# Plain fp32 products and a layer norm from PSUM in the last stage of a linear-attention block

### Which function is being tuned?

```python
xn = layernorm(x, norm_scale, norm_bias)
q, k, v = xn @ Wq + bq, xn @ Wk + bk, xn @ Wv + bv
k, v = where(mask, -inf, k), where(mask, 0, v)
q = softmax(q, over the 32 columns of a head)
k = softmax(k, over the 2048 rows)
attn = einsum('bhse,bhsd->bhed', k, v)          # 32 x 32 per head
y = einsum('bhtd,bhed->bhte', q, attn)
scale, shift = split(silu(emb) @ film_emb_W + film_emb_b)
h = layernorm(y) * (1 + scale) + shift          # with film_norm_scale, film_norm_bias
return x + silu(h) @ film_out_W + film_out_b
```

### What does the change do?

The split of softmax(q) (`eT_high`, `eT_low`) and of R (`R_hl`) is gone. `attend` multiplies `eq` and `R32` in fp32, with a single product per block, into one PSUM bank per tile. `y_low` and the addition are gone: `bn_stats` and `y_norm` read y from PSUM. PSUM of a tile is free when `y_norm` has read it, not when the addition has. TensorE's loop of the last stage is written out. The other engines keep their loops.

```diff
@@ ScalarE
-                def eT_high(i, u):
-                    need(act, y_done, n0 + i - 1)
-                    a.activation(zT_h[:, u, :, :], eq[:, i, :].rearrange("p (c t) -> p c t", c=C),
-                                 ACT.Copy).then_inc(eTh_ready, 1)
...
-                def y_low(i, u):
-                    act.wait_ge(y_done, n0 + i + 1)
-                    need(act, y_evac, n0 + i - 1)
-                    a.activation(y_lo[:, u, :].rearrange("p (k j c) -> p k j c", k=2, j=2), y_bank(u)[:, :, :, 1, :],
-                                 ACT.Copy).then_inc(yb_s, 1)
...
                 def next_zT(i):
                     act.wait_ge(t_done, n0 + TILES + i + 1)
-                    act.wait_ge(y_done, n0 + TILES - 1 + i)
...
-                pipeline(act, -3, TILES, *P4_LOOP, [(1, silu), (3, y_low), (1, s_high), (5, eT_high)],
+                pipeline(act, -3, TILES, *P4_LOOP, [(1, silu), (1, s_high)],
@@ VectorE
                     def attn_out(j):
                         dve.wait_ge(at_done, C * b + j + 1)
...
-                            op1=ALU.mult).then_inc(r32_s, 1)
-                        dve.wait_ge(r32_s, C * b + j + 1)
...
-                        v.tensor_copy(R_hl[:, j, 0, :], R32[:, j, :]).then_inc(rh_s, 1)
-                        dve.wait_ge(rh_s, C * b + j + 1)
-                        v.tensor_tensor(R_hl[:, j, 1, :], R32[:, j, :], R_hl[:, j, 0, :].bitcast(F32),
-                                        ALU.subtract).then_inc(r_ready, 1)
+                            op1=ALU.mult).then_inc(r_ready, 1)
...
                 def y_out(i, u):
-                    dve.wait_ge(yb_s, n0 + i + 1)
-                    v.tensor_tensor(y32[:, u, :].rearrange("p (k j c) -> p k j c", k=2, j=2), y_bank(u)[:, :, :, 0, :],
-                                    y_lo[:, u, :].rearrange("p (k j c) -> p k j c", k=2, j=2),
-                                    ALU.add).then_inc(y_evac, 1)
-                    dve.wait_ge(y_evac, n0 + i + 1)
-                    v.bn_stats(bst[:, u, :], y32[:, u, :])
+                    dve.wait_ge(y_done, n0 + i + 1)
+                    v.bn_stats(bst[:, u, :], PS[:, u, :])
...
-                    v.tensor_scalar(yn[:, u, :], y32[:, u, :], mv[:, u, 0:1], rstd[:, u:u + 1], ALU.subtract,
+                    v.tensor_scalar(yn[:, u, :], PS[:, u, :], mv[:, u, 0:1], rstd[:, u:u + 1], ALU.subtract,
                                     ALU.mult).then_inc(yn_ready, 1)
...
-                pipeline(dve, -3, TILES - 3, *P4_LOOP, [(-1, result), (2, y_norm), (3, y_out), (5, eT_low)],
+                pipeline(dve, -3, TILES - 3, *P4_LOOP, [(-1, result), (2, y_norm), (3, y_out)],
@@ TensorE
                 def attend(i, u):
-                    pe.wait_ge(eTl_ready, n0 + i + 1)
-                    need(pe, y_evac, n0 + i - 1)
+                    if i == 0:
+                        pe.wait_ge(te_kept, n0 + TILES)
+                    need(pe, yn_ready, n0 + i - 1)
                     for j in range(C):
...
-                        y_ps = y_bank(u)[:, j // 2, j % 2, :, :]
-                        nc.tensor.matmul(y_ps, zT_h[:, u, j, :], R_hl[:, j, :, :], start=True, stop=False)
-                        last = nc.tensor.matmul(y_ps[:, 0, :], zT_l[:, u, j, :], R_hl[:, j, 0, :], start=False,
-                                                stop=True)
+                        last = nc.tensor.matmul(y_bank(u)[:, j, :], eq[:, i, j * P:(j + 1) * P], R32[:, j, :],
+                                                start=True, stop=True)
...
-                pipeline(pe, 0, TILES - 3, *P4_LOOP, [(1, transpose_y), (3, attend), (0, project_out)])
+                for i in range(TILES - 3):
+                    transpose_y(i + 1, (i + 1) % 2)
+                    attend(i + 3, (i + 3) % 2)
+                    project_out(i, i % 2)
```

More of the change, by code:

```diff
@@ L72, in cond_block @@
         R32 = sb("attnT32", [P, C, P])
-        R_hl = sb("attnT_high_low", [P, C, 2, P], F32R)
         colbuf = sb("colbuf", [P, D])
@@ L119, in cond_block @@
         film = z32[0:2 * B, 12:14, :]
-        y32 = z32[:, 2:4, :]
         yn = z32[:, 4:6, :]
@@ L123, in cond_block @@
         xb = z32[:, 8:10, :]
-        y_lo = z32[:, 10:12, :]
         ob = z32[:, 14:16, :]
@@ L128, in y_bank @@
         def y_bank(u):
-            return PS[:, 2 * u:2 * u + 2, :].rearrange("p k (j s c) -> p k j s c", j=2, s=2)
+            return PS[:, u, :].rearrange("p (j c) -> p j c", j=C)
         x_in = [sem("x_in_0"), sem("x_in_1")]
@@ L141, in cond_block @@
         w_high, w_low = sem("w_high"), sem("w_low")
-        vec01_in, qsum_s, en_ready, yb_s = sem("vec01_in"), sem("qsum_s"), sem("softmax_q"), sem("y_low_s")
+        vec01_in, qsum_s, en_ready = sem("vec01_in"), sem("qsum_s"), sem("softmax_q")
         vecT, vec_ready, nbW_s, nbsum_s, cps_done, ckq_s, cv_s = (
@@ L155, in cond_block @@
             sem(n) for n in ("ks_ready", "ek_ready", "ekh_s", "ekl_ready", "zh_ready", "zl_ready", "acc_s", "g_done"))
-        g_blk, den_done, rden_ready, gn_ready, gt_done, gth_ready, gtl_ready, at_done, r32_s, rh_s, r_ready = (
+        g_blk, den_done, rden_ready, gn_ready, gt_done, gth_ready, gtl_ready, at_done, r_ready = (
             sem(n) for n in ("g_blk", "den_done", "rden_ready", "gn_ready", "gt_done", "gth_ready", "gtl_ready",
-                             "at_done", "r32_s", "rh_s", "r_ready"))
-        te_done, eTh_ready, eTl_ready, y_done, rq_s, y_evac, mv2_ready, ve2_s, rstd2_ready, yn_ready = (
-            sem(n) for n in ("te_done", "eTh_ready", "eTl_ready", "y_done", "rq_s", "y_evac", "mv2_ready",
+                             "at_done", "r_ready"))
+        te_done, y_done, rq_s, mv2_ready, ve2_s, rstd2_ready, yn_ready = (
+            sem(n) for n in ("te_done", "y_done", "rq_s", "mv2_ready",
                              "ve2_s", "rstd2_ready", "yn_ready"))
@@ L947, in _ @@
                 ek_split(TILES - 1, 1)
[L949 to L955, removed]
                 dve.wait_ge(den_done, b + 1)
@@ L968, in attn_out @@
                         dve.wait_ge(at_done, C * b + j + 1)
+                        if b and j == 0:
+                            dve.wait_ge(y_done, n0)
                         v.scalar_tensor_tensor(
@@ L971, in attn_out @@
                             in1=same_head[:, :, :].rearrange("p h d -> p (h d)"), op0=ALU.add,
-                            op1=ALU.mult).then_inc(r32_s, 1)
-                        dve.wait_ge(r32_s, C * b + j + 1)
-                        if b and j == 0:
-                            dve.wait_ge(y_done, n0)
-                        v.tensor_copy(R_hl[:, j, 0, :], R32[:, j, :]).then_inc(rh_s, 1)
-                        dve.wait_ge(rh_s, C * b + j + 1)
-                        v.tensor_tensor(R_hl[:, j, 1, :], R32[:, j, :], R_hl[:, j, 0, :].bitcast(F32),
-                                        ALU.subtract).then_inc(r_ready, 1)
+                            op1=ALU.mult).then_inc(r_ready, 1)
                 attn_out(C - 1)
@@ L1057, in _ @@
                     stats(b + 1, 2, 0)
-                    dve.wait_ge(eTl_ready, n0 + TILES)
+                    dve.wait_ge(y_done, n0 + TILES)
                     q_add(b + 1, 0, 0)
@@ L1287, in attend @@
                 def attend(i, u):
-                    pe.wait_ge(eTl_ready, n0 + i + 1)
-                    need(pe, y_evac, n0 + i - 1)
+                    if i == 0:
+                        pe.wait_ge(te_kept, n0 + TILES)
+                    need(pe, yn_ready, n0 + i - 1)
                     for j in range(C):
-                        if isinstance(i, int) and i < 2:
+                        if i == 0:
                             pe.wait_ge(r_ready, C * b + j + 1)
-                            if j < 2:
-                                pe.wait_ge(r32_s, C * b + (4 if i else 2))
-                        y_ps = y_bank(u)[:, j // 2, j % 2, :, :]
-                        nc.tensor.matmul(y_ps, zT_h[:, u, j, :], R_hl[:, j, :, :], start=True, stop=False)
-                        last = nc.tensor.matmul(y_ps[:, 0, :], zT_l[:, u, j, :], R_hl[:, j, 0, :], start=False,
-                                                stop=True)
+                        last = nc.tensor.matmul(y_bank(u)[:, j, :], eq[:, i, j * P:(j + 1) * P], R32[:, j, :],
+                                                start=True, stop=True)
                     last.then_inc(y_done, 1)
@@ L1334, in _ @@
                 if more:
-                    pe.wait_ge(y_evac, n0 + TILES - 1)
+                    pe.wait_ge(yn_ready, n0 + TILES - 1)
                     project_k(TILES, 0)
@@ L1339, in _ @@
                 if more:
-                    pe.wait_ge(y_evac, n0 + TILES)
                     project_q(TILES, 0)
```

### What did one profiled run look like?

The page is one execution under the profiler, slowest core; times in us unless marked ns, Lnnn a source line. Parts: engine busy times, 40 slices in busy tenths (PEclk is TensorE's granted clock), DMA queues, the critical chain, the costliest instruction groups (busy, mean ns, idle before and its releaser), DMA issues.

```text
span 544.5 us, 8400 instructions
## 1 busy us (share of the span) xinstructions
PE 490.8 (90%) x2416; PEld 389.2 (71%) x2416; DVE 446.6 (82%) x708; ACT 252.9 (46%) x491; POOL 315.8 (58%) x332
## 2 busy tenths in 40 slices
PE   4987999999788689899989999999997899899996
PEld 3766788877555368777768878888765678688775
DVE  5789988879878967899985688888697896799995
ACT  5864333324334434766642333333232443766662
POOL 2477854446545540788883245444475991488883
PEclk9999999999878999999989999999997999899999
DMA  8611111002022310133332111110100000033333
GB/s 258 208 40 40 38 39 39 19 1 77 2 77 77 116 40 1 56 119 116 116 117 78 59 58 39 39 39 20 39 1 1 0 0 1 1 117 116 116 120 112
DMA packets 19393, 34.70 MB, mean 64 GB/s; under 512 B 2572, under 2 KB 2600, under 8 KB 19368
## 3 DMA queue, kind: packets, MB, share of 16 engines
q1 hardware_dynamic: 19352, 34.38, 19.7%
q10 hardware_dynamic: 16, 0.00, 0.0%
HBM read 25.99 MB, written 8.39 MB: 63 GB/s over the span
## 4 chain that ended last, share of the span: by engine, by line
PE 45%; DVE 31%; issue 10%; POOL 8%; ACT 3%; DVEq 2%; DMA 0%; POOLq 0%; ACTq 0%
PE PS L1071 13%; PE PS L1073 12%; PE PS L1072 12%; PE PS L1077 5%; DVE z L1015 4%; DVE bn_parts L1008 4%; DVE z L1004 3%; DVE ek_high L887 3%; DVE ek_low L889 3%; POOL mean_var L410 3%; POOL rstd L412 3%; DVE k L882 1%; DVE zT_low L896 1%; DVE eq L919 1%; DVE mean_var L1010 1%
## 5 line engine op out<-in xcount | busy, mean ns | idle before, releaser
L390 POOL TENSOR_TENSOR z_low<-z,z_high 128x512 fp32r<-128x512 f32 x32 | 49.7, 1555 | 41.4 <-ACT z_high L562 41.4
L1071 PE MATMUL PS<-z_high,ek_high 128*128 128x512 f32 x128 | 56.0, 438 | 16.4 <-DVE ek_low L889 13.9
L681 ACT ACTIVATE z<-PS,filmB,filmA 128x128 f32<-128x128 f32 x128 | 48.1, 456 | 47.5 <-PE PS L1077 46.4
L355 POOL TENSOR_TENSOR exp_q<-exp_q,rq 128x512 f32<-128x512 f32 x28 | 29.4, 1050 | 69.6 <-DVE rq L756 69.6
L1071 PE MATMUL PS<-Wo_high,ek_high 128*128 128x512 f32 x128 | 53.0, 414 | 1.4 <-DVE ek_low L1040 1.0
L1071 PE MATMUL PS<-Wk_high,zT_high 128*128 128x512 f32 x128 | 53.9, 421 | 0.1
L1072 PE MATMUL PS<-z_low,ek_high 128*128 128x512 f32 x128 | 52.9, 413 | 0.0
L1073 PE MATMUL PS<-z_high,ek_low 128*128 128x512 f32 x128 | 52.9, 413 | 0.0
L1071 PE MATMUL PS<-Wq_high,zT_high 128*128 128x512 f32 x128 | 52.8, 413 | 0.0
L495 ACT ACTIVATE exp_q<-eq 128x512 f32<-128x512 f32 (+1 forms) x32 | 20.2, 632 | 68.6 <-PE PS L1077 50.0
L1073 PE MATMUL PS<-Wk_high,zT_low 128*128 128x512 f32 x128 | 51.2, 400 | 0.0
(11 more groups left out here) (150 smaller groups left out, 1321.8 us busy)
## 6 DMA issues: line engine op xcount, KB each, us to landing
xs<-in_x SPq DMA_DIRECT2D x62, 256.0 KB, 2.7
out<-z SPq DMA_DIRECT2D x32, 256.0 KB, 2.0
z<-in_L_cond_film_emb_W SPq DMA_DIRECT2D x8, 256.0 KB, 2.8
k<-in_L_cond_film_emb_W SPq DMA_DIRECT2D x8, 256.0 KB, 3.1
k<-in_L_cond_Wk SPq DMA_DIRECT2D x4, 256.0 KB, 4.4
k<-in_L_cond_Wq SPq DMA_DIRECT2D x4, 256.0 KB, 7.2
eq<-in_L_cond_Wv SPq DMA_DIRECT2D x1, 1024.0 KB, 8.0
eq<-in_L_cond_film_out_W SPq DMA_DIRECT2D x1, 1024.0 KB, 8.3
```

The costliest lines, as they stand in the source:

```text
L355: g.tensor_tensor(heads(es[:, :]), heads(es[:, :]), per_head(rq[:, u, :]), ALU.mult).then_inc(en_ready, 1)
L390: g.tensor_tensor(z_l[:, u, :], z32[:, i, :], z_h[:, u, :].bitcast(F32), ALU.subtract).then_inc(zl_ready, 1)
L681: a.activation(s32[:, u, c * P:(c + 1) * P], PS[:, 6, c * P:(c + 1) * P], ACT.Silu, bias=filmB[:, c, b:b + 1], scale=filmA[:, c, b:b + 1]) ...
L1071: nc.tensor.matmul(out_ps, lh, rh, start=start, stop=False)
```

### What were the times without the change?

| what | value |
|---|---|
| time, median of 3 | 545.67 us (543.21 to 545.96) |
| span of the profiled execution | 544.5 us |
| TensorE products busy | 490.8 us (90%) |
| VectorE busy | 446.6 us (82%) |
| ScalarE busy | 252.9 us (46%) |
| GpSimd busy | 315.8 us (58%) |
| chain that ended last, by engine | TensorE 45%, VectorE 31%, issue 10%, GpSimd 8% |
| last stage, 250 to 275 us: busy of 25 us | TensorE 24.1, VectorE 23.4, ScalarE 15.9, GpSimd 22.0 |
| granted TensorE clock there | 1.00 |
| one step of the last stage, in the loop | 4.55 us |

### What happened to the run time?

Faster: a run takes 3.3% less time than it did.

The changed kernel takes 527.68 us, the median of 4 runs (525.51 to 527.95), beside 544.54 us for the kernel before. The ratio of the two is 0.9668, with a 95% interval of 0.9635 to 0.9702. That is 17 to 18 us less; the profiled executions differ by 18.6 us (544.5 and 525.9 us of span).

A forecast was written before the change was run, and what follows sets the result against it. The prediction took a VectorE and GpSimd ring of 4.55 us per tile to bound the last stage, then TensorE at about 4.15 us. 545.7 less 12 (steps) and 6 (filling), a little given back, made 529 us, range 523 to 537.

The forecast's parts named there:

- the ring: Last stage, VectorE and GpSimd in turn: normalising, adding y's halves, bn_stats, epsilon, power; 4.55 us, to fall to 3.1-3.9.
- TensorE's floor: Last stage: TensorE idles only some 0.3 us of a step, so its own work allows about 4.1 to 4.2 us.
- The new pace: Last stage after the change: about 4.15 us per tile, where one tile had taken 4.55 us.
- the subtraction of the low part: VectorE's subtraction making softmax(q)'s low part, last stage: claimed to be beside the path; no saving of its own was given.
- The fp32 products as dear as those of the parts: TensorE's attention products, last stage: claimed to cost as before, still eight instructions a tile, each with a weight load.
- the way to the other side: TensorE's fp32 weight loads not overlapping: 0.22 us per instruction instead of 0.12, step 4.95 us, time 552 us; slower given 0.04.
- unrolling counts for nothing: Writing out TensorE's loop of the last stage: claimed to save nothing.
- The steps: Tile-to-tile advances of the last stage: 0.4 us saved on each of some 30, 12 us in all.
- Filling: Start of the last stage, twice: copy, addition, two slower steps and a split saved, 3 us per batch, 6 in all.

### Why was the prediction right, and where a term was not?

**The main cause.** In the last stage of the kernel before, each tile went through a ring of dependent passes on VectorE and GpSimd, and one turn took 4.38 to 4.55 us, while TensorE's own work for a tile takes 4.10 us. The change shortens the ring in three ways: the addition is gone, the normalising pass takes 0.81 us from PSUM instead of 1.44, and GpSimd's epsilon pass takes 0.19 us instead of 0.54 to 0.71. TensorE, which was waiting, now runs without a gap. With one VectorE pass of 512 columns put back where the addition was, and another of two SBUF operands put back where the low part of softmax(q) was subtracted, and the fp32 products kept, the step went back to 4.37 to 4.46 us and the time to 538.4 us (0.992 of the kernel before, where the change has 0.967). With either of them alone it stayed at 4.10 us: 529.2 us (0.972) with the first, 526.3 us (0.972) with the second and y copied by ScalarE. In all of these the normalising pass read SBUF and was slow, so its move to PSUM was not needed.

**That the ring bound, and would stop binding: right.** The prediction had the step of 4.55 us go round VectorE and GpSimd, and TensorE's floor of 4.1 to 4.2 us as the next limit. The new pace was forecast at 4.15 us and measured at 4.10. The ring came out shorter than the 3.1 to 3.9 us forecast: its passes add up to 2.4 us. The forecast of 529 us lies 1.3 us from the 527.68 us measured.

**That the subtraction of the low part was beside the path: wrong.** It filled a gap on VectorE, but it ran together with GpSimd's epsilon pass over one column, which is in the ring, and that pass took 0.54 to 0.71 us beside it against 0.19 us without it. So 0.35 to 0.5 us of every even turn came from an instruction whose result the ring did not use. With y copied by VectorE and a subtraction of the same length that took one operand from PSUM, the epsilon pass was 0.19 us, the step 4.10 us and the time 528.0 us, though VectorE was busy for 24.3 us of 25. The error cost the sum nothing, since the addition's removal was enough to bring TensorE to the front. But the subtraction's removal was enough too: with a VectorE copy as long as the addition still in the ring, the step was 4.10 us. A forecast for the subtraction alone would have missed the whole gain of the steps.

**The fp32 products as dear as those of the parts: right.** Eight instructions took 0.89 us a tile, against 0.96 forecast (0.12 each), 0.11 us each with their weight loads overlapped; the way to the other side, with 0.22 us each and 552 us, did not come about. Before the change TensorE, when it was behind and catching up, already ran steps of 4.13 us, so little of its work was saved. Form matters all the same: with three products of the parts in one bank, twelve instructions, the step was 4.54 us and the time 538.7 us (0.989).

**That unrolling counts for nothing: right.** The kernel before with that loop alone written out took 544.4 us, ratio 1.000.

**The steps: 12 us forecast, 6.7 us measured.** This is the term that was mis-sized: 0.4 us on some 30 steps. Twenty-two steps are even. They went from 4.47 us to 4.10 in the first batch, about as forecast, but from 4.34 in the second, where TensorE had fallen behind in the filling, in a step of 5.77 us at a low clock, and ran four steps at 4.13 us while it caught up.

**Filling: 6 us forecast, 5.1 us measured.** The way from the attention matrix to the first transposed y became 1.1 us shorter in each batch, though a copy, an addition and a split fell out of it: the 13 products that keep TensorE busy there now end last (the transposes follow them without a wait), and hide the rest. The next two tiles gave 0.7 us in the first batch and 2.2 in the second. There 1.4 us are the clock: in the kernel before it was 0.50 from 473 to 475 us, after a wait of 2.0 us, and the changed kernel has 1.00. The catching up gave most of that back, so filling and even steps together gained nearly the same in both batches beyond the first y, 4.8 and 4.9 us.

**Not forecast: 5.0 us at the ends.** From tile 13 on, the change of batch is 3.3 us shorter and the tail 1.7 us. Before, TensorE waited 1.9 us at the change of batch for VectorE to normalise the next batch's first tile, behind y's passes; after, 0.3 us. The other 1.6 us are nearly all the clock: right behind that wait it was 0.50 from 282 to 284 us in the kernel before, and 1.00 after the change. With a VectorE copy and an SBUF subtraction put back into the changed kernel, TensorE waited 1.9 us too, but the clock stayed at 1.00, and the stretch behind the wait took 6.55 us where the kernel before took 8.02. Whether the wait brings the low clock was not tested. The tail was not isolated, and 1.7 us more, ahead of the last stage, are within what executions differ by. The missing and the extra terms cancelled: the sum was right partly by luck.

### What carries over to other kernels?

When two engines hand a tile back and forth, add up one turn of the ring and compare it with the busiest engine's work per tile: a change saves at most the difference between the two in each even step (here 4.38 to 4.55 against 4.10 us), however much shorter the ring becomes. Look for what else runs during the ring's short instructions: a pass outside the ring can lengthen one inside it. It shows as a short instruction that ends when its neighbour ends. Reading one operand of the pass from PSUM was worth as much here as leaving the pass out (ratios of 0.973 and 0.972 to the kernel before).

### What did the runs show of the hardware?

A 512-column VectorE pass over two SBUF operands held up a one-column GpSimd pass until it was nearly done: 0.64 us in place of 0.19 us, and with one operand in PSUM 0.19 us again. It goes the other way too: where the VectorE pass started while GpSimd's subtraction over 512 columns was still running, it took 0.98 to 1.11 us instead of 0.69. The Trainium skill, "SBUF — State Buffer", section "SBUF: two separate sides", says that a VectorE instruction with two SBUF inputs and a GpSimd instruction that reads SBUF take one shared port in turn, whichever starts first; the traces agree.

The normalising pass (one tensor operand, SBUF to SBUF) took 0.55 us in the kernel before where GpSimd was idle and 1.44 us beside its residual addition of 1.30 us, and ended about 0.3 us after that addition. From PSUM it took 0.80 to 0.81 us in all 32 instances of the changed kernel: slower than alone from SBUF, and the same beside GpSimd's addition.

A plain fp32 product of 128 columns is two instructions, each 0.11 us behind the last. A 128-column product of fp32r parts is one instruction, also 0.11 us behind the last. Where a block needs three of those, the plain product takes a third less of TensorE's time.

TensorE's granted clock fell to 0.50, the level of 1.2 GHz, twice in or behind the last stages of the kernel before, each time after TensorE had waited about 2 us. A 512-column product then followed the last by 0.43 us instead of 0.23, and one such stretch cost 1.4 to 1.6 us.
